# Attention scores from two float32r parts in 50-row stacks, one head in each half of the array's rows, and a mask that VectorE adds

## The chip, the cores and the metric

The kernel runs on one core of a Trainium2 chip. The metric is the device time of one execution in microseconds (us); less is better.

## The reference

One layer: causal attention of 16 heads of width 16 on x of 16 x 1024 x 256, a projection, a residual and a layernorm, then a linear layer whose input is rounded to fp8 steps, a residual and a second layernorm. Both dense weights of the attention are scaled by a spectral norm. What matters here is the middle:

```python
qkv = sn_dense(batch, W_qkv, u_qkv, sigma_qkv)
q, k, v = jnp.split(qkv, 3, axis=-1)          # 16 heads of 16
att = jnp.einsum('bhqd,bhkd->bhqk', q, k) * scale
att = jnp.where(causal[None, None] == 0, big_neg, att)
att = jax.nn.softmax(att, axis=-1)
x = jnp.einsum('bhqk,bhkd->bhqd', att, v)
x = _layernorm(batch + sn_dense(x, W_proj, u_proj, sigma_proj))
```

## The kernel before

Four blocks run one after another. `weights_block` scales the weights. `project_block` (L250) makes q, k and v and stores them to HBM scratch. `attend_block` (L559) does the attention. `finish_block` (L881) does the projection, the norms and the linear layer.

**Projection.** The loop runs over 32 halves of 512 rows. For each of NG = 4 groups of four heads, TensorE multiplies q and k together (L334, f32, two matmuls of 512 columns into `qk_ps[g % 2]`). The result is split into three bf16 parts whose sum is the f32 value: ScalarE rounds the first (L379), VectorE takes it from the result (`left`, L396), ScalarE rounds the second (L381), GpSimd takes that from `left` for the third (L417). TensorE may write `qk_ps` again once `left` is ready (L332). SyncE stores the parts (L289) and v (L292).

**Attention.** A unit of work is a group: one batch element and four heads, all 1024 queries and keys. There are 64. Sixteen-wide heads leave most rows of the array empty, so each head has a stack of ROWS = 96 rows: six pairs of parts (`Q_PARTS`, `K_PARTS`), whose products summed give q.k at f32 accuracy in one bf16 matmul. Three more rows (STACK = 99) carry minus the row maximum, again as three bf16 parts, against rows of ones in the k stack, so that the scores come out with the maximum taken off. `load_stacks` (L544) loads a group's stacks by 12 DMAs of 128 KB.

For every group TensorE computes the scores twice. Once as "max" jobs (`MAXIMA`, L454): blocks of 128 queries against up to 512 keys into one of RING = 3 PSUM banks, followed for a block on the diagonal by a matmul (L730) of the identity with `W["causal"]` that adds the mask; VectorE reduces the bank (L797). A job of 128 keys takes four heads, one of 256 keys two heads, the others one: 38 jobs per group, 22 with a mask. Then "split" (GpSimd, L866 to L873) cuts the maxima into three bf16 parts, "shift" (TensorE L738, VectorE L811, SyncE L651) transposes them and moves them into the q stack. The second time as "scores" (L687), keys by queries, in 12 steps of two pairs of heads (512, 384, 256 or 128 columns). ScalarE takes exp of each pair (L764), GpSimd zeroes what lies above the diagonal (L850), and "values" (L707) multiplies by v and by ones, in f32, four heads side by side in the array's columns. "evacuate" (ScalarE L772) and "out" (TensorE L745, VectorE L815 and L820, SyncE L658) transpose, divide and store.

**Order.** All engines walk the same list of events, made by `group_events` (L500): the maxima of group u + 1 are laid between the scores and values of group u, in proportion to estimated costs (L507). Each engine is strictly in order, so a wait of TensorE for a free ring bank (L716) holds the scores behind it. The prologue runs group 0's maxima alone; then a hardware loop of 15 iterations runs four groups each, and an epilogue ends with a group that has no maxima beside it.

## Time and profile before

| | us |
|---|---|
| median of 3 runs (lowest, highest) | 2962.72 (2961.14, 2963.59) |
| the profiled execution: span from first to last instruction | 2961.2 |
| projection | 28 to 400 |
| attention | 424 to 2530 |
| finish | 2530 to 2961 |

The profile is of one execution. Its span, 2961.2 us, leaves 1.5 us to the median of the runs, which also have what lies around the span. The busy times of an engine are sums over its instructions; matmuls overlap in the array and their ends are modelled, so that a TensorE at 90% need not be at its peak, and starts are the better measure of its pace. The granted clock of TensorE (PEclk) is a share of 2.4 GHz.

### The profile page before, as it was taken

Reading aid. Unit: us, or ns where it says so; the run is one execution under the profiler, and the core shown is the slowest. Engines: PE = TensorE matmul, PEld = TensorE weight load, DVE = VectorE, ACT = ScalarE, POOL = GpSimd, SP = SyncE. Lnnn points to the kernel's source line nnn. Section 1 sums busy time; section 2 is a strip of 40 time slices with the busy share of each in tenths; the row PEclk is TensorE's granted clock in tenths of the full one; section 3 lists DMA queues with packets and bytes.
Section 4 is the critical chain, followed back from the end, with each engine's and each line's share of the span. In section 5 each row is a group of like instructions: output and inputs, shape, how many; then the busy total and the mean of one; then the engine's idle time right before and its main releaser. Section 6 shows DMA issues by size and latency. Waiting matters only on the chain. (4 is left out here: it accounts for less than half of the span.)

```text
span 2961.2 us, 62282 instructions
## 1 busy us (share of the span) xinstructions
PE 2630.4 (89%) x17940; PEld 1248.0 (42%) x17940; DVE 2098.1 (71%) x3947; ACT 1607.9 (54%) x2213; POOL 885.2 (30%) x1491
## 2 busy tenths in 40 slices
PE   6999969988989898988989898988989899766765
PEld 3555534433434343433434343433434344455554
DVE  3444448867768686867768686867768688399997
ACT  2444436655656565655656565655656566444443
POOL 2434322222222222222222222222222222266675
PEclk9999979999999999999999999999999999899998
DMA  4666675445444454445444454445445452234442
GB/s 137 228 231 229 230 166 70 67 61 76 59 61 67 61 75 60 67 62 76 59 61 68 62 74 61 67 62 75 61 59 70 61 73 37 77 128 127 130 141 83
DMA packets 266284, 275.55 MB, mean 93 GB/s; under 512 B 87329, under 2 KB 204194, under 8 KB 266018
## 3 DMA queue, kind: packets, MB, share of 16 engines
q1 hardware_dynamic: 249122, 255.15, 45.6%
q10 hardware_dynamic: 16896, 16.78, 1.6%
q8 instruction: 176, 2.88, 0.4%
q14 instruction: 90, 0.74, 0.1%
HBM read 169.61 MB, written 100.66 MB: 91 GB/s over the span
## 5 line engine op out<-in xcount | busy, mean ns | idle before, releaser
L764 ACT ACTIVATE a_probs<-a_s 128x1024 f32<-128x1024 f32 (+3 forms) x1536 | 1218.1, 810 | 840.8 <-PE a_s L687 823.3
L797 DVE TENSOR_REDUCE a_neg_part<-a_ring 128x1 f32<-128x512 f32 (+3 forms) x1728 | 1044.3, 660 | 193.2 <-PE a_ring L723 122.6
L687 PE MATMUL a_s<-a_q,a_k 99*128 99x512 bf16 (+3 forms) x3072 | 773.4, 334 | 137.2 <-issue 135.8
L723 PE MATMUL a_ring<-a_k,a_q 96*128 96x512 bf16 (+3 forms) x3072 | 809.3, 334 | 25.1 <-PEq L277 23.9
L850 POOL TENSOR_SCALAR_AFFINE_SELECT a_probs<-a_probs 128x512 f32<-128x512 f32 x512 | 324.8, 634 | 1542.6 <-ACT a_probs L764 1542.6
L707 PE MATMUL a_pv<-a_probs,a_v 128*32 128x512 f32 (+3 forms) x6144 | 660.6, 502 | 0.5 <-POOL a_probs L850 0.3
L797 DVE TENSOR_REDUCE a_neg_max<-a_ring 128x1 f32<-128x384 f32 (+3 forms) x704 | 410.1, 633 | 236.3 <-PE a_ring L730 195.5
L687 PEld LDWEIGHTS a_s<-a_q,a_k 99*128 99x128 bf16 x3072 | 226.7, 98 | 713.1 <-ACT a_probs L764 428.9
L723 PEld LDWEIGHTS a_ring<-a_k,a_q 96*128 96x128 bf16 x3072 | 281.8, 99 | 335.2 <-DVE a_neg_part L797 81.4
L730 PE MATMUL a_ring<-w_causal,w_ident_b 128*128 128x128 bf16 (+2 forms) x1408 | 354.2, 252 | 0.0
L334 PE MATMUL p_qkp<-p_xt,w_qk 128*128 128x512 f32 x512 | 233.1, 605 | 0.9 <-DVE p_xt L389 0.9
L417 POOL TENSOR_TENSOR p_parts<-p_left,p_parts 128x512 bf16<-128x512 f32 x128 | 148.1, 1157 | 226.7 <-ACT p_parts L381 226.7
L396 DVE TENSOR_TENSOR p_left<-p_qkp,p_parts 128x512 f32<-128x512 f32 x128 | 88.6, 692 | 171.6 <-ACT p_parts L379 171.6
L707 PEld LDWEIGHTS a_pv<-a_probs,a_v 128*32 128x32 f32 x6144 | 121.6, 108 | 209.0 <-issue 140.9
L730 PEld LDWEIGHTS a_ring<-w_causal,w_ident_b 128*128 128x128 bf16 x1408 | 140.6, 100 | 26.9
L334 PEld LDWEIGHTS p_qkp<-p_xt,w_qk 128*128 128x128 f32 x512 | 92.5, 191 | 122.7 <-issue 78.6
L381 ACT ACTIVATE p_parts<-p_left 128x512 bf16<-128x512 f32 x128 | 80.6, 630 | 99.7 <-DVE p_left L396 99.7
L379 ACT ACTIVATE p_parts<-p_qkp 128x512 bf16<-128x512 f32 x128 | 74.6, 583 | 104.7 <-PE p_qkp L334 104.7
L1025 ACT ACTIVATE f_scaled<-f_x,w_inv_input_scale 128x1024 f32<-128x1024 f32 x32 | 36.8, 1149 | 171.8 <-DVE f_x L1078 171.8
L987 PE MATMUL f_projps<-w_proj,f_ot 128*128 128x256 f32 x512 | 119.5, 388 | 5.1 <-DVE f_y L1071 3.6
L344 PE MATMUL p_vp<-w_v,p_xt 128*128 128x256 f32 x512 | 115.8, 379 | 0.0
L1078 DVE TENSOR_SCALAR f_x<-f_y,f_mv,f_rstd 128x256 f32<-128x256 f32 x128 | 102.6, 861 | 9.2 <-POOL f_rstd L1113 7.4
(102 smaller groups left out, 1959.6 us busy)
## 6 DMA issues: line engine op xcount, KB each, us to landing
scratch_qk<-p_parts SPq DMA_DIRECT2D x96, 512.0 KB, 3.6
a_k<-scratch_qk SPq DMA_DIRECT2D x384, 128.0 KB, 6.4
a_q<-scratch_qk SPq DMA_DIRECT2D x384, 128.0 KB, 6.8
p_x<-L_attn_batch SPq DMA_DIRECT2D x32, 512.0 KB, 5.0
scratch_v<-p_v SPq DMA_DIRECT2D x32, 512.0 KB, 5.1
a_vin<-scratch_v SPq DMA_DIRECT2D x64, 256.0 KB, 9.2
scratch_out<-a_out_n SPq DMA_DIRECT2D x128, 128.0 KB, 2.3
f_x<-L_attn_batch SPq DMA_DIRECT2D x32, 512.0 KB, 3.3
```

The costliest lines, as they stand in the source:

```text
L334: last = nc.tensor.matmul(qk_ps[g % 2][:], W["qk"][:, c, g, :], x_t[h][:, c, :], start=c == 0, stop=c == KC - 1)
L344: last = nc.tensor.matmul(v_ps[i][:, t % 2, :], x_t[h][:, c, t * P:(t + 1) * P], W["v"][:, c, :], start=c == 0, stop=c == KC - 1)
L417: nc.gpsimd.tensor_tensor(parts[h][:, 2, g, :], left[g % 2][:], parts[h][:, 1, g, :], ALU.subtract).then_inc(lo_ready, 1)
L687: last = nc.tensor.matmul(s_ps[pair][:, i, 0:cols], k_stack[buf][0:STACK, h, kt * P:(kt + 1) * P], q_stack[buf][0:STACK, h, first:first + ...
L707: last = nc.tensor.matmul(pv_ps[32 * h:32 * h + 32, at:at + cols], v_ones[u % 2][:, kt, h, :], probs[s % PROBS][:, h, 0:cols], start=kt == ...
L723: last = nc.tensor.matmul(bank[:, h * n:(h + 1) * n], q_stack[buf][0:ROWS, h0 + h, qt * P:(qt + 1) * P], k_stack[buf][0:ROWS, h0 + h, k0:k ...
L730: last = nc.tensor.matmul(diagonals, W["ident_b"][:], W["causal"][:].unsqueeze(1).to_broadcast([P, heads, P]), start=False, stop=True)
L764: nc.scalar.activation(probs[s % PROBS][:, 2 * pair:2 * pair + 2, 0:cols], s_ps[pair][:, :, 0:cols], ACT.Exp, scale=SCALE).then_inc(exp_do ...
L797: nc.vector.tensor_reduce(to, bank[:, 0:heads * n].rearrange("p (h k) -> p h k", h=heads), AX.X, ALU.max, negate=True).then_inc(ring_free, 1)
L850: nc.gpsimd.affine_select(out=block_, in_=block_, compare_op=ALU.is_ge, fill=0.0, base=0, pattern=[[0, HG], [1, P]], channel_multiplier=-1 ...
L987: last = nc.tensor.matmul(proj_ps[:, t, :], o_t[h][:, c, t * P:(t + 1) * P], W["proj"][:, c, :], start=c == 0, stop=c == KC - 1)
L1078: last = nc.vector.tensor_scalar(x1[h][:, t, :], y1[h][:, t, :], mean_var[0][:, t, 0:1], rstd[0][:, t:t + 1], ALU.subtract, ALU.mult)
```

## The change

- `project_block` makes two parts instead of three, of type float32r: ScalarE writes the first, VectorE the second straight into `parts`. GpSimd has no work in the block; `left` and the second ScalarE pass are gone. The scratch tensor has 2 parts of 4 bytes instead of 3 of 2.
- The stack of a head has three pairs of parts (48 rows) and two shift rows (50). Even heads lie in partitions 0 to 49, odd heads in 64 to 113 (`side_rows`), so that a matmul of a head uses one half of the array's rows. A stack's DMAs are again 12 of 128 KB, with rows of 4 KB instead of 2 KB.
- The mask matmul is gone. `W["causal"]` is a 128 x 512 f32 tile, and VectorE does add-and-max (`tensor_tensor_reduce`) for each head of a masked block; unmasked blocks keep `tensor_reduce`. A job of 128 keys now takes one head, so there are 44 jobs per group; those of 256 keys take heads (0, 2) and (1, 3).
- The split has two steps on GpSimd instead of four; the shift's transposes are f32; the shift's copy on VectorE is 8 x 512 f32 instead of 12 x 512 bf16.
- The k stack's extra rows hold -1, written by 16 DMAs at the block's start instead of four ScalarE passes. VectorE's wait for a ring bank becomes `wait_apart`, a wait with a semaphore increment behind it.
- The places of the shift and out jobs in `job_list` and the jobs' costs are adapted.

```diff
-Q_PARTS = (0, 0, 0, 1, 1, 2)
-K_PARTS = (0, 1, 2, 0, 1, 0)
+Q_PARTS = (0, 0, 1)
+K_PARTS = (0, 1, 0)
 ROWS = len(Q_PARTS) * HD
-STACK = ROWS + 3
+STACK = ROWS + 2
+SIDES = 2
+SIDE = P // SIDES
+SLOTS = HG // SIDES
+def side_rows(h, first, last):
+    at = SIDE * (h % SIDES)
+    return slice(at + first, at + last)
...
-        parts = [m.sb(f"p_parts{h}", [P, 3, NG, HALF], BF16) for h in range(2)]
+        parts = [m.sb(f"p_parts{h}", [P, 2, NG, HALF], FP32R) for h in range(2)]
...
-                        wait_past(pe, left_ready, NG * n + g - 1)
+                        wait_past(pe, lo_ready, NG * n + g - 1)
...
                         nc.scalar.activation(parts[h][:, 0, g, :], qk_ps[g % 2][:], ACT.Copy).then_inc(hi_ready, 1)
-                        act.wait_ge(left_ready, NG * n + g + 1)
-                        nc.scalar.activation(parts[h][:, 1, g, :], left[g % 2][:], ACT.Copy).then_inc(mid_ready, 1)
...
+                        nc.vector.tensor_tensor(parts[h][:, 1, g, :], qk_ps[g % 2][:],
+                                                parts[h][:, 0, g, :].bitcast(FP32), ALU.subtract
+                                                ).then_inc(lo_ready, 1)
...
-            per = min(HG, HALF // n)
-            out += [(qt, h, per, k0, n) for h in range(0, HG, per)]
+            if n == 2 * P:
+                out += [(qt, (0, 2), k0, n), (qt, (1, 3), k0, n)]
+            else:
+                out += [(qt, (h,), k0, n) for h in range(HG)]
...
-    out.insert(23, ("out", 0, 0))
-    out.insert(MAXIMA_HALF + 3, ("shift", 1, 0))
+    out.insert(26, ("out", 0, 0))
+    out.insert(MAXIMA_HALF + 4, ("shift", 1, 0))
     out.insert(10, ("out", -1, 1))
-    out.insert(3, ("shift", 0, 1))
+    out.insert(4, ("shift", 0, 1))
...
-    cost = {"max": lambda i: MAXIMA[i][2] * MAXIMA[i][4] + 64, "out": lambda c: 700, "shift": lambda c: 350}
+    cost = {"max": lambda i: len(MAXIMA[i][1]) * (MAXIMA[i][3] + 64), "out": lambda c: 700, "shift": lambda c: 350}
...
+                sp.wait_ge(minus_ready, 1)
+                for i in range(NG):
+                    for h in range(HG):
+                        ones_rows = k_stack[i][side_rows(h, ROWS, STACK), h // SIDES, :]
+                        sp.dma_start(ones_rows.bitcast(FP32), minus_ones[:]).then_inc(k_ones_ready, 16)
...
                             last = nc.tensor.matmul(s_ps[pair][:, i, 0:cols],
-                                                    k_stack[buf][0:STACK, h, kt * P:(kt + 1) * P],
-                                                    q_stack[buf][0:STACK, h, first:first + cols],
+                                                    k_stack[buf][rows, slot, kt * P:(kt + 1) * P],
+                                                    q_stack[buf][rows, slot, first:first + cols],
                                                     start=True, stop=True)
...
-                        if masked:
-
-                            diagonals = bank[:, 0:heads * n].rearrange("p (h k) -> p h k", h=heads)[:, :, n - P:n]
-                            last = nc.tensor.matmul(diagonals, W["ident_b"][:],
-                                                    W["causal"][:].unsqueeze(1).to_broadcast([P, heads, P]),
-                                                    start=False, stop=True)
...
+                            if k0 + n == (qt + 1) * P:
+                                last = nc.vector.tensor_tensor_reduce(
+                                    out=masked[e[3] % RING][:, i * n:(i + 1) * n], in0=scores, in1=W["causal"][:, HALF - n:HALF], scale=1.0,
+                                    scalar=MASKED, op0=ALU.add, op1=ALU.max, accum_out=to[:, h:h + 1])
+                            else:
+                                last = nc.vector.tensor_reduce(to[:, h:h + 1], scores, AX.X, ALU.max)
+                        last.then_inc(ring_free, 1)
```

## Rows read from the trace of the kernel before

**Rows 1.** The page, its part of busy times, the whole kernel.
```profile
PE 2630.4 (89%) x17940; PEld 1248.0 (42%) x17940; DVE 2098.1 (71%) x3947; ACT 1607.9 (54%) x2213; POOL 885.2 (30%) x1491
```

**Rows 2.** Busy time by stretch: length, then PE, PEld, DVE, ACT, POOL, clock, DMA.
```profile
28.00:394.00 366.00, 362.00 (x1260) 213.27 (x1260) 149.13 (x220) 160.01 (x284) 144.42 (x125) 0.99 0.66 222
394.00:2530.00 2136.00, 1973.42 (x14622) 798.77 (x14622) 1581.98 (x2881) 1269.92 (x1655) 475.40 (x1090) 0.95 0.47 66
2530.00:2961.00 431.00, 286.99 (x2040) 231.02 (x2038) 353.44 (x804) 177.68 (x274) 262.65 (x261) 0.96 0.37 118
```

**Rows 3.** TensorE's timeline at two successive back edges: start us, us, instruction, idle before.
```profile
1140.88 1.03 PE L687 MATMUL a_s<-a_q,a_k 99*128 99x512 bf16 x2 [9.64 <-issue]
...
1274.08 1.03 PE L687 MATMUL a_s<-a_q,a_k 99*128 99x512 bf16 x2 [9.76 <-issue]
```

**Rows 4.** The timeline, one step of attention, TensorE.
```profile
1200.82 0.38 PE L723 MATMUL a_ring<-a_k,a_q 96*128 96x512 bf16 x1
1201.04 0.22 PE L730 MATMUL a_ring<-w_causal,w_ident_b 128*128 128x128 bf16 x1
1201.19 1.06 PE L707 MATMUL a_pv<-a_probs,a_v 128*32 128x512 f32 x8
...
1202.19 0.28 PE L687 MATMUL a_s<-a_q,a_k 99*128 99x128 bf16 x2
```

**Rows 5.** TensorE's timeline, four transposes of f32 tiles, 128 columns each.
```profile
1211.55 0.61 PE L745 MATMUL a_ring<-w_ident,a_out_t 128*128 128x128 f32 x4
```

**Rows 6.** VectorE's timeline, eight maxima jobs in a row.
```profile
1216.85 4.86 DVE L797 TENSOR_REDUCE a_neg_part<-a_ring 128x1 f32<-128x512 f32 x8
```

**Rows 7.** Groups by form, VectorE, attention: count | busy us, mean ns | idle before.
```profile
L797 DVE TENSOR_REDUCE a_neg_part<-a_ring 128x1 f32<-128x512 f32 x1280 | 814.6, 681 | 146.1 <-PE a_ring L723 122.6 <-PE a_ring L730 23.5
L811 DVE COPY a_shift_t<-a_ring 12x512 bf16<-12x512 bf16 x128 | 52.7, 412 | 72.4 <-PE a_ring L738 72.3
```

**Rows 8.** VectorE's timeline, the weights block's multiply-and-add operations.
```profile
11.30 0.96 DVE L203 CUSTOM_DVE_ANT_0 product<-qkv_raw,u_qkv 128x768 f32<-128x768 f32 x1
12.19 0.08 DVE L203 DVE_READ_ACCUMULATOR2_ANT wu<- 128x1 f32 x1
12.31 0.43 DVE L203 CUSTOM_DVE_ANT_0 product<-proj_raw,u_proj 128x256 f32<-128x256 f32 x1
12.66 0.08 DVE L203 DVE_READ_ACCUMULATOR2_ANT wu<- 128x1 f32 x1
12.78 0.42 DVE L203 CUSTOM_DVE_ANT_0 product<-proj_raw,u_proj 128x256 f32<-128x256 f32 x1
```

**Rows 9.** Groups of the whole kernel: the mask matmuls, three weight loads, an f32 copy.
```profile
L723 PEld LDWEIGHTS a_ring<-a_k,a_q 96*128 96x128 bf16 x3072 | 281.8, 99 | 335.2 <-DVE a_neg_part L797 81.4 <-issue 44.4 <-DVE a_shift_t L811 16.4
L730 PE MATMUL a_ring<-w_causal,w_ident_b 128*128 128x128 bf16 (+2 forms) x1408 | 354.2, 252 | 0.0
L745 PEld LDWEIGHTS a_ring<-w_ident,a_out_t 128*128 128x128 f32 x512 | 59.2, 141 | 13.5 <-issue 1.0
L334 PEld LDWEIGHTS p_qkp<-p_xt,w_qk 128*128 128x128 f32 x512 | 92.5, 191 | 122.7 <-issue 78.6 <-DVE p_left L396 42.5
L389 DVE COPY p_xt<-p_xtp 128x512 f32<-128x512 f32 x32 | 21.8, 681 | 5.7 <-PE p_xtp L323 5.7
```

**Rows 10.** Busy time by stretch: the prologue of attention, where maxima run alone.
```profile
424.00:450.00 26.00, 24.52 (x88) 8.68 (x86) 23.91 (x42) 15.47 (x6) 2.76 (x11) 0.57 0.54 66
```

**Rows 11.** Waits in attention, in total us, times, longest.
```profile
PEld a_ring L723 <- DVE a_neg_part L797: 81.4, 275, 0.7
```

**Rows 12.** The timeline of the projection, one group of q and k and its neighbours.
```profile
50.73 0.58 ACT L379 ACTIVATE p_parts<-p_qkp 128x512 bf16<-128x512 f32 x1
51.34 0.69 DVE L396 TENSOR_TENSOR p_left<-p_qkp,p_parts 128x512 f32<-128x512 f32 x1 [1.18 <-ACT p_parts L379]
52.06 0.63 ACT L381 ACTIVATE p_parts<-p_left 128x512 bf16<-128x512 f32 x1 [0.76 <-DVE p_left L396]
52.60 0.58 ACT L379 ACTIVATE p_parts<-p_qkp 128x512 bf16<-128x512 f32 x1
```

More of the change, by code:

```diff
@@ L18 @@
 FP32 = mybir.dt.float32
+FP32R = mybir.dt.float32r
 BF16 = mybir.dt.bfloat16
@@ L287, in store @@
                     sp.wait_ge(lo_ready, NG * (n + 1))
-                    for part in range(3):
+                    for part in range(2):
                         sp.dma_start(S["qk"][bass.ds(b, 1), :, part, :, cols].rearrange("a g r n -> r (a g) n"),
-                                     parts[h][:, part]).then_inc(stored[h], 16)
+                                     parts[h][:, part].bitcast(FP32)).then_inc(stored[h], 16)
                     sp.wait_ge(v_copied, 2 * n + 2)
@@ L409, in _ @@
                 copy_v(2 * nb - 1, nb - 1, 1)
-            @block.gpsimd
-            def _(pool):
-                def half(n, b, h):
-                    wait_past(pool, stored[h], stores * b + 16)
-                    for g in range(NG):
-                        pool.wait_ge(mid_ready, NG * n + g + 1)
-                        nc.gpsimd.tensor_tensor(parts[h][:, 2, g, :], left[g % 2][:], parts[h][:, 1, g, :],
-                                                ALU.subtract).then_inc(lo_ready, 1)
-                over_halves(pool, half)
 STEPS = [(c, kt) for c in range(2) for kt in range(HT * (c + 1))]
@@ L520, in lay_jobs @@
                 break
-            todo.pop(0)
-            jobs_spent += cost[kind](x)
-            if not missing:
-                out.append((kind, u + du, x))
+            for kind, du, x in todo[:1 + (kind == "max")]:
+                todo.pop(0)
+                jobs_spent += cost[kind](x)
+                if not missing:
+                    out.append((kind, u + du, x))
     for s in range(NS):
@@ L546, in load_stacks @@
     for r in range(len(Q_PARTS)):
-        rows = slice(r * HD, (r + 1) * HD)
         for stack, part, first in ((T["k_stack"], K_PARTS[r], GD), (T["q_stack"], Q_PARTS[r], 0)):
             src = S["qk"][bass.ds(b, 1), g, part, first:first + GD, :]
-            eng.dma_start(stack[g][rows, :, :], src.rearrange("a (h d) n -> (a d) h n", h=HG)
-                          ).then_inc(T["stack_loaded"][g], 16)
+            src = src.rearrange("a (s y d) n -> y (a d) s n", y=SIDES, d=HD)
+            for side in range(SIDES):
+                eng.dma_start(stack[g][side_rows(side, r * HD, (r + 1) * HD), :, :].bitcast(FP32), src[side]
+                              ).then_inc(T["stack_loaded"][g], 16)
 def load_v(eng, S, T, b, g):
@@ L719, in handle @@
                             pe.wait_ge(stack_loaded[buf], stack_load * (it + u // NG + 1))
-                        qt, h0, heads, k0, n = MAXIMA[x]
-                        masked = k0 + n == (qt + 1) * P
-                        for h in range(heads):
-                            last = nc.tensor.matmul(bank[:, h * n:(h + 1) * n],
-                                                    q_stack[buf][0:ROWS, h0 + h, qt * P:(qt + 1) * P],
-                                                    k_stack[buf][0:ROWS, h0 + h, k0:k0 + n],
-                                                    start=h == 0, stop=h == heads - 1 and not masked)
@@ L727, in handle @@
-                        if masked:
-                            diagonals = bank[:, 0:heads * n].rearrange("p (h k) -> p h k", h=heads)[:, :, n - P:n]
-                            last = nc.tensor.matmul(diagonals, W["ident_b"][:],
-                                                    W["causal"][:].unsqueeze(1).to_broadcast([P, heads, P]),
-                                                    start=False, stop=True)
+                        qt, heads, k0, n = MAXIMA[x]
+                        for i, h in enumerate(heads):
+                            rows, slot = side_rows(h, 0, ROWS), h // SIDES
+                            last = nc.tensor.matmul(bank[:, i * n:(i + 1) * n],
+                                                    q_stack[buf][rows, slot, qt * P:(qt + 1) * P],
+                                                    k_stack[buf][rows, slot, k0:k0 + n],
+                                                    start=i == 0, stop=i == len(heads) - 1)
@@ L788, in handle @@
                         bank = ring[e[3] % RING]
-                        dve.wait_ge(ring_full, number + 1)
+                        if kind == "max" and MAXIMA[x][0] == 0 and not start_of_all:
+                            dve.wait_ge(split_step, 2 * (2 * group - 1))
+                        wait_apart(dve, seen, ring_full, number + 1)
                     if kind == "max":
-                        qt, h0, heads, k0, n = MAXIMA[x]
-                        if qt == 0 and not start_of_all:
-                            dve.wait_ge(split_step, 4 * (2 * group - 1))
@@ L795, in handle @@
[L795 to L798 removed]
+                        qt, heads, k0, n = MAXIMA[x]
+                        to = row_max[:, qt] if qt < HT else row_part[:, k0 // HALF, qt - HT]
@@ new lines, in handle @@
+                        for i, h in enumerate(heads):
+                            scores = bank[:, i * n:(i + 1) * n]
+                            if k0 + n == (qt + 1) * P:
[4 more added lines that the diff above has]
+                                last = nc.vector.tensor_reduce(to[:, h:h + 1], scores, AX.X, ALU.max)
@@ L853, in handle @@
                     if kind == "split":
-                        steps = 4 * (2 * group + x)
+                        steps = 2 * (2 * group + x)
                         if not start_of_all:
```

85 lines of the change are left out of this document (37 added, 48 removed).

## The prediction, made before the changed kernel was run

> **What bounds the kernel now.** I read the page's busy times first [rows 1]: TensorE 89%, VectorE 71%, ScalarE 54%. That is a mean over stages, so the busy times by stretch come next [rows 2]: projection 366 us, attention 2136 us, finish 431 us. The change touches the first two. In both TensorE is busy nearly throughout, at a granted clock near 1.0 of 2.4 GHz. In attention VectorE is busy 1582 us, 24.7 us for each of the 64 groups.
>
> The timeline at the loop's back edges tells what a group costs [rows 3]. Four groups take 1274.08 - 1140.88 = 133.2 us, and 9.7 us of that TensorE stands still at the edge, waiting for nothing the profile shows. So a group costs 30.9 us of work, and VectorE could do its share in 24.7: TensorE is the bound. Its pace, from starts: 512 bf16 columns take 0.22 us (1200.82 to 1201.04, [rows 4]), a column per clock at 2.4 GHz. Per group scores have 4 x 4608 = 18432 columns (7.7 us), maxima the same (7.7), 22 masks (1408/64, [rows 9]) 4096 (1.7). Values in f32 take 8 records of 512 columns in about 0.85 us (1.06 less the tail that runs past the last record); by columns 7.7 us per group. Transposes of f32 take (0.61 - 0.27)/3 = 0.11 us for 128 columns, two clocks a column [rows 5]; out is 8 of them (0.9), shift in bf16 8 at half that (0.45). Sum 26.2 us. Around values the array loses time: the mask of 0.05 us started at 1201.04, values at 1201.19, the next scores at 1202.19 after 0.85 us of columns: 0.24 us in and out, 12 times a group, 2.9 us. That makes 29.1 of 30.9; the rest is a slow clock after the edge and waits, of which TensorE's for a ring bank are small (81.4 us, [rows 11]).
>
> **Part by part: TensorE in attention.** The masks go: -1.7 us and nothing in their place there. Scores and maxima become float32r matmuls in half the rows. The trace has neither float32r nor half-row matmuls. Bounds of the column rate are bf16 (one clock, [rows 4]) and the f32 transposes (two clocks, [rows 5]); a true f32 matmul, in two records of two clocks, is the far end. I take one clock, since the operands are rounded to what the array can multiply at once, which is the reason for splitting them in two parts. Whether two heads' matmuls run side by side: values do so for four column strips [rows 4], which is the nearest row; scores alternate halves and write different banks, so I take 3.8 us for scores, and for maxima, which are broken up by ring waits, 3.8 to 7.7. Weight loads: 96 per group, 99 ns each in bf16, 141 or 191 ns in f32 [rows 9]; if f32 loads set the pace, scores and maxima take at least 96 x 0.141 = 13.5 us instead of 7.7 to 11.5. The shift's transposes in f32 cost +0.45, and shift and out are now changes of shape too: 16 x 0.24 = 3.8 instead of 2.9. Sum: (7.7 to 13.5) + 7.7 + 0.9 + 0.9 + 3.8 = 21.0 to 26.8 us, against 29.1. TensorE falls behind VectorE as the bound, so what it saves beyond that is worth nothing.
>
> On the column rate the Trainium skill (FP8 and Floating Point Precision, TensorE Precision Notes) sets a reduced-precision reading of f32, cut to 22 bits, against true FP32 with four passes; no row here shows float32r. Against the change speaks the Trainium skill's TensorE: Matmul & The Clock Gate, Weight-path perf modes: the fast weight load is on only for other types than FP32. The trace agrees for f32 (141 and 191 ns against 99); by that rule the loads take the 13.5 us bound above.
>
> **VectorE in attention.** Now 30 reduces of 512 columns and 8 of 384. Eight in a row take 4.86 us, so one costs (4.86 - 0.68)/7 = 0.60 us from start to start [rows 6, 7], and one of 384 0.46: 21.6 us. After: 16 reduces of 512 stay (9.6 us), and 32 add-and-max follow, 8 each of 128, 256, 384 and 512 columns. The nearest rows are the weights block's multiply-and-add of the same operation [rows 8]: 768 columns to the next start 12.31 - 11.30 = 1.01 us, 256 columns 0.47, so N x 1.05 ns + 0.20, with the accumulator's read of 0.08 in it. Each of these waits for the one before, which not all will; without that wait I put the constant at 0.17. The sum over 10240 columns is 10.7 us + 32 x (0.17 to 0.20) = 16.1 to 17.1. The maxima cost 25.7 to 26.7 instead of 21.6. The two shift copies go from 0.41 to 0.68 each (as the f32 copy, [rows 7, 9]), +0.5. Six more jobs and a semaphore increment after each wait I price at zero to 0.03 us x 44 = 1.3. VectorE goes from 24.7 to between 28.7 (24.7 + 4.1, less overlap of neighbours) and 31.6; I take 29.2, near the low end, since 24.7 counts the overlapping ends as busy.
>
> **What is late next.** VectorE. It idles only when three banks (about 2 us of jobs) are empty. The prologue is the stretch where VectorE alone set the pace: busy 23.9 of 26 us [rows 10]. In the loop, TensorE goes off for values (1.1 us) and a pair of scores (0.3) between jobs; three jobs of 512 cover that, three of 128 (1.0 us) do not. I take 1.3 us a group, with bounds 0 and 4. So a group costs 30.5 us. At the back edge VectorE drains the ring and then waits; I take 9.5 us lost. An iteration is 4 x 30.5 + 9.5 = 131.5 us against 133.2; over 63/4 = 15.75 of them -27 us.
>
> **The rest.** Projection: ScalarE, VectorE, ScalarE follow each other in a ring of 52.60 - 50.73 = 1.87 us per group [rows 12], and TensorE has 8 x 0.213 = 1.71. Without the second pass TensorE's own columns are left, 0.16 us less for each of four groups, at most 0.64 us per half; the first groups of a half find both banks free and don't wait today, so I take a third of it: -0.2 us x 32 = -7 us (bounds 0 and -20). A half then has 6.8 us of q and k, 0.9 of transposes and 3.4 of v, 11.1 us. GpSimd's part vanishes from beside it. The stores grow from 2.0 to 2.5 MB a half; with a DMA share of 0.66 at 222 GB/s [rows 2] and 3.0 MB in 11.1 us, it stays under 0.9, hidden; in the tail before attention, where nothing covers them, 1 MB more costs 2 us (bounds -5 to +5, the rows being longer). The prologue's maxima are VectorE's: +4 us. The 16 DMAs of -1 stand in SyncE's queue ahead of the first shift DMAs and stack loads, some 7 us at 0.4 us of issue, an estimate; the prologue of 22 us hides them, since the first scores come after it. The split is two steps shorter, off the path. Stack loads have the same count and bytes.
>
> Sum: 2961.2 - 27 - 7 + 2 + 4 = 2933; with 1.5 us to the median, 2935 us.
>
> **The rivals.**
> - VectorE becomes a worse bound than TensorE was (slower). Its place is the maxima jobs; its price the add-and-max's constant, the extra semaphores and gaps when the ring runs dry. It decides when a group costs more than 30.9 us, 0.4 above my value. With 31.6 + 2 = 33.6 us an iteration is 143.9: +169, less 1, some 3130 us at worst; the middle 3040. For it: 0.4 us is less than either unknown. Against it: maxima in a row ran without gaps [rows 6].
> - A clean gain: adds at the low price, no gaps. 28.7 us a group, iteration 124.3, -140 - 1: 2822 us.
> - float32r streams at two clocks a column. TensorE: scores 7.7, maxima 7.7 to 15.4, values 7.7, rest 5.6: 28.7 to 36.4, with waits some 33: iteration 141.7, +134: 3096 us. At true f32's rate over 4000.
> - The halves do not run side by side. TensorE: 7.7 + 7.7 + 7.7 + 5.6 = 28.7, or with f32 loads on the path over 30: two engines near their bounds, about 31.5 us, iteration 135.5, +36: 2998 us.
> - The clock falls as TensorE idles. In the prologue, maxima alone had 0.57 [rows 10], in the finish at two thirds busy 0.96 [rows 2]. If a third of attention ran at 1.2 GHz, TensorE's 25 us would be 33 and iterations 141: about 3085 us.
>
> The last is weighed by the Trainium skill as well (TensorE: Matmul & The Clock Gate, A second HAM failure mode): short idles between groups of matmuls can make the clock swing. The trace agrees only in the prologue.
>
> **How the numbers follow.** Forecast (a group at 29.5 to 30.7 us) 0.30, clean gain 0.20, VectorE's worse bound 0.22, slower float32r 0.12, no pairing 0.08, clock 0.08. The measurement can tell about 0.2%, 6 us. Faster by more: nearly all of the first two, 0.49. Slower by more: 0.43. Between, 0.08. The forecast's own range is 2870 to 2950. For 8 in 10 the range reaches to the clean gain's 2810 and to 3140, leaving out the true f32 rate and the ends of the rest.
>
> **What would show it.** Starts of an add-and-max of 512 columns 0.72 us apart, VectorE over 90% busy between back edges; matmuls of two heads of a pair starting within 0.15 us; iterations of 131.5 us; ring waits of TensorE well above 81 us; halves of 11.1 us in the projection. It is wrong if 512 float32r columns take over 0.3 us, if the granted clock in the loop is under 0.9, or if VectorE still waits for TensorE as long as it does now (146 us at its largest group, [rows 7]).

## The result, and the profile of the changed kernel

| | before | after |
|---|---|---|
| median, us (lowest, highest) | 2962.72 (2961.14, 2964.75) | 3497.51 (3451.03, 3542.25) |
| profiled execution, span | 2961.2 | 3534.1 |

Two of the five runs after (3535.88 us, which is the profiled one, and 3542.25) lie over 1.5% above the fastest, so the ratio and every difference below go by the other three, mean 3472 us, and for the other kernels too by the runs within 1.5% of their fastest. The ratio is 1.172, 95% interval 1.166 to 1.178, the loss 509 us. The forecast was 2935 us, range 2810 to 3140: the wrong sign, and outside the range. The five runs spread over 2.6%, where those of the kernel before lie within 0.2%. The page after, its busy times, the slices of TensorE and its clock, and the costliest groups:

```profile
PE 3070.7 (87%) x16532; PEld 1489.5 (42%) x16532; DVE 2258.4 (64%) x6635; ACT 1530.3 (43%) x2081; POOL 673.0 (19%) x1108
...
PE   7999799898989898988889888889898989867675
...
PEclk9999776766676667676767688877666666889998
...
L797 DVE CUSTOM_DVE_ANT_0 a_masked<-a_ring,w_causal 128x128 f32<-128x128 f32 (+3 forms) x2048 | 919.4, 487 | 440.1 <-PE a_ring L731 417.4
L731 PE MATMUL a_ring<-a_k,a_q 48*128 48x512 f32 (+3 forms) x3072 | 950.4, 474 | 222.1 <-DVE a_row_part L801 67.7
...
L731 PEld LDWEIGHTS a_ring<-a_k,a_q 48*128 48x128 f32 x3072 | 513.1, 243 | 547.3 <-DVE a_row_part L801 196.1
```

Beside [rows 1], VectorE has 160 us more work and a smaller share: it did not become the bound. The clock row falls where attention begins and comes back where it ends. Busy time by stretch (the columns of [rows 2]):

```profile
28.00:394.00 366.00, 361.37 (x1276) 219.47 (x1277) 151.01 (x223) 93.90 (x161) 0.00 (x0) 0.98 0.76 268
394.00:450.00 56.00, 35.85 (x106) 19.41 (x108) 31.95 (x113) 5.14 (x7) 5.18 (x11) 0.54 0.58 146
450.00:3000.00 2550.00, 2287.03 (x12528) 975.40 (x12530) 1640.04 (x5239) 1198.04 (x1566) 384.16 (x784) 0.72 0.31 51
3100.00:3534.00 434.00, 289.14 (x2056) 233.36 (x2052) 353.69 (x804) 178.38 (x276) 263.01 (x261) 0.95 0.35 117
```

Projection and finish are as before; the loss is all in attention, where the granted clock is 0.72 after 0.95. The clock has two levels, 2.4 and 1.2 GHz, so 0.72 is 56% of the time at 1.2. Part of one step of attention at the upper level, from the timeline (TensorE, its loads and VectorE), and TensorE at one back edge:

```profile
1503.16 0.39 PE L695 MATMUL a_s<-a_q,a_k 50*128 50x256 f32 x2
1503.27 0.19 PEld L731 LDWEIGHTS a_ring<-a_k,a_q 48*128 48x128 f32 x2
1503.38 0.40 PE L731 MATMUL a_ring<-a_k,a_q 48*128 48x512 f32 x2
...
1503.97 0.69 DVE L797 CUSTOM_DVE_ANT_0 a_masked<-a_ring,w_causal 128x512 f32<-128x512 f32 x1 [0.49 <-PE a_ring L731]
1504.59 0.08 DVE L797 DVE_READ_ACCUMULATOR2_ANT a_row_part<- 128x1 f32 x1
1504.59 0.69 DVE L797 CUSTOM_DVE_ANT_0 a_masked<-a_ring,w_causal 128x512 f32<-128x512 f32 x1
...
1677.61 0.80 PE L695 MATMUL a_s<-a_q,a_k 50*128 50x512 f32 x2 [3.75 <-issue]
```

Three readings. Scores of 256 columns start at 1503.16 and the load behind them at 1503.27, the matmul at 1503.38: here the load does not overlap the stream ahead and stands in the open for 0.11 us. That is not so at every place: behind the pair of 512 columns at 1503.38 the next scores start at 1503.62, 0.24 us later, 0.03 more than 512 columns take. Two add-and-max of 512 columns start 0.62 us apart, with the accumulator's read in it. And TensorE's stop at this back edge is 3.75 us, not 9.7.

For comparisons I use one more number, from the busy times between 500 and 2500 us: the us per group are 2000 us x (TensorE's instructions per group) / (those recorded in that stretch). Before: 2000 x 230 / 13919 = 33.0. After: 2000 x 208 / 9872 = 42.1, from the profiled run, which is 64 us longer than the 3472 (about 1 us per group). A few records can be missing, so it is good to about 2%; the groups of before are 133.2 / 4 = 33.3 by [rows 3].

### The profile page after: what moved, and what is told of

Read it like the earlier page. It is cut to its first block and busy times, and to the rows that moved or that the text cites. A ratio compares the mean times of both kernels' runs of the same rounds, so it can differ in the third digit from the quotient of the medians.

```text
span 3534.1 us, 64744 instructions
## 1 busy us (share of the span) xinstructions
PE 3070.7 (87%) x16532; PEld 1489.5 (42%) x16532; DVE 2258.4 (64%) x6635; ACT 1530.3 (43%) x2081; POOL 673.0 (19%) x1108
## 3 DMA queue, kind: packets, MB, share of 16 engines
q8 instruction: 160, 2.62, 0.3%
## 5 line engine op out<-in xcount | busy, mean ns | idle before, releaser
L797 DVE CUSTOM_DVE_ANT_0 a_masked<-a_ring,w_causal 128x128 f32<-128x128 f32 (+3 forms) x2048 | 919.4, 487 | 440.1 <-PE a_ring L731 417.4
L731 PE MATMUL a_ring<-a_k,a_q 48*128 48x512 f32 (+3 forms) x3072 | 950.4, 474 | 222.1 <-DVE a_row_part L801 67.7
L715 PE MATMUL a_pv<-a_probs,a_v 128*32 128x512 f32 (+3 forms) x6144 | 899.1, 668 | 0.3 <-POOL a_probs L853 0.3
L695 PE MATMUL a_s<-a_q,a_k 50*128 50x512 f32 (+3 forms) x3072 | 816.3, 507 | 40.7 <-issue 39.1
L801 DVE TENSOR_REDUCE a_row_part<-a_ring 128x1 f32<-128x512 f32 x1024 | 647.4, 684 | 293.5 <-PE a_ring L731 290.9
L731 PEld LDWEIGHTS a_ring<-a_k,a_q 48*128 48x128 f32 x3072 | 513.1, 243 | 547.3 <-DVE a_row_part L801 196.1
L695 PEld LDWEIGHTS a_s<-a_q,a_k 50*128 50x128 f32 x3072 | 386.4, 244 | 779.4 <-issue 523.8
L400 DVE TENSOR_TENSOR p_parts<-p_qkp,p_parts 128x512 fp32r<-128x512 f32 x128 | 88.5, 691 | 155.4 <-ACT p_parts L387 155.4
L815 DVE CAST a_shift_t<-a_ring 8x512 fp32r<-8x512 f32 x128 | 86.9, 679 | 106.5 <-PE a_ring L741 91.7
L747 PE MATMUL a_ring<-w_ident,a_out_t 128*128 128x128 f32 x512 | 125.2, 391 | 28.6 <-ACT a_out_t L774 28.6
```

Source lines behind the costliest of these rows:

```text
L400: nc.vector.tensor_tensor(parts[h][:, 1, g, :], qk_ps[g % 2][:], parts[h][:, 0, g, :].bitcast(FP32), ALU.subtract).then_inc(lo_ready, 1)
L695: last = nc.tensor.matmul(s_ps[pair][:, i, 0:cols], k_stack[buf][rows, slot, kt * P:(kt + 1) * P], q_stack[buf][rows, slot, first:first + ...
L715: last = nc.tensor.matmul(pv_ps[32 * h:32 * h + 32, at:at + cols], v_ones[u % 2][:, kt, h, :], probs[s % PROBS][:, h, 0:cols], start=kt == ...
L731: last = nc.tensor.matmul(bank[:, i * n:(i + 1) * n], q_stack[buf][rows, slot, qt * P:(qt + 1) * P], k_stack[buf][rows, slot, k0:k0 + n], ...
L747: last = nc.tensor.transpose(bank[:, t * P:(t + 1) * P], out_t[x][:, t * P:(t + 1) * P], W["ident"][:])
L797: last = nc.vector.tensor_tensor_reduce(out=masked[e[3] % RING][:, i * n:(i + 1) * n], in0=scores, in1=W["causal"][:, HALF - n:HALF], scal ...
```

## The experiments

**What the side-by-side pairs give.** Pairs of scores take heads of the same half of the array.

```diff
-                            h = 2 * pair + i
+                            h = pair + 2 * i
```

> The changed kernel, with the two heads of a pair of scores taken from the same half of the array's rows (heads 0 and 2, then 1 and 3), so that they can't run side by side. Theory A (TensorE has too little work for its clock: granted 0.72 in attention, the loop swings between its two levels): the array is busy longer, the clock rises, the time stays or falls, 3350 to 3500 us. Theory B (VectorE's add-and-max sets the pace and holds TensorE): no change, 3500 us within 1%. Theory C (float32r matmuls are slow themselves): 3.8 to 7.7 us more for each of 64 groups, 3740 us or more.

3855.93 us (3821.55 to 3890.32); clock 0.65 between 500 and 2500 us (after: 0.73), 47.6 us per group. The time rose by 349 us (3821.55 against 3472). Pairing is real: in the changed kernel the second head of a pair starts 3 ns behind the first in the median, 30 ns on average. It is worth more than the pair's 3.8 us of columns a group (243 us), and the clock went down with it. Theories A and B missed; C had the time (3740 us or more), though not for its reason, since the clock moved.

**More TensorE work.** Every matmul of scores is issued twice.

```diff
+                            for _ in range(2):
+                                last = nc.tensor.matmul(s_ps[pair][:, i, 0:cols],
...
```

> The changed kernel, with every scores matmul issued twice into the same place (the second overwrites the first; the result is the same). Theory A: the added work keeps the clock up and the kernel gets faster although TensorE does more: 3100 to 3350 us, granted clock over 0.85. Theory B: TensorE's extra work hides behind VectorE or adds a little: 3500 to 3600 us at the same clock. Theory C: 48 more matmuls a group, 3750 us or more.

3422.83 us (3413.30 to 3432.35), ratio 1.155 (1.147 to 1.162): 48 matmuls a group more, and 49 us less than 3472. The gain is small, but the two intervals lie apart (1.147 to 1.162, 1.166 to 1.178). Its row stands with others below; its clock is 0.86, as theory A had it, and its time is over A's 3100 to 3350. That the clock is a cause, and no by-product of a kernel that is slow for another reason, rests on this run: work was added, nothing taken away.

**Scores and maxima both twice** (the same edit at the maxima as well).

> The changed kernel with every scores and every maxima matmul issued twice (result the same). If the low clock is what costs (theory A), the clock goes to 0.95 and the time stays under 3500 although 96 matmuls a group are added. If the loads and changes of shape cost the time at either clock, every added matmul shows with its load and stream: 3600 us or more even at a high clock.

3589.65 us, ratio 1.212 (1.206 to 1.217), clock 0.92: with 96 matmuls more the clock is nearly whole, and the work itself costs the time: 117 us over 3472, where theory A had under 3500.

**The mask back on TensorE**, the rest of the change kept.

```diff
-                            if k0 + n == (qt + 1) * P:
-                                last = nc.vector.tensor_tensor_reduce(
...
+                        if k0 + n == (qt + 1) * P:
...
+                            last = nc.tensor.matmul(diagonals, W["ident_b"][:],
...
```

> The changed kernel with one part undone: the mask is again a bf16 matmul of the whole array (22 becomes 28 jobs with a mask, 4096 columns a group), and VectorE reduces every block with the plain reduce. Everything else stays (float32r, halves, 44 jobs). Theory A: more array work, clock over 0.8, 3150 to 3400 us. Theory B: VectorE has 5 us less a group and is no bound: under 3150 us. Theory C: no better than 3450 us.

4321.42 us (4259.84 to 4383.00), clock 0.60. Theories A and B missed by far; C, no better than 3450, holds. 28 small matmuls a group of full height among half-height ones cost 788 us (4259.84 against 3472). From a maxima matmul to the mask behind it took on average 293 ns at the upper clock and 507 at the lower; in the kernel before it took 168 at the upper. With half-height stacks VectorE's mask is by far the cheaper of the two; what it costs against no mask comes below.

**VectorE's mask alone**, in the kernel before.

```diff
-                        if masked:
...
-                            last = nc.tensor.matmul(diagonals, W["ident_b"][:],
...
+                        if k0 + n == (qt + 1) * P:
+                            for i in range(heads):
+                                last = nc.vector.tensor_tensor_reduce(
...
```

> The kernel before with one part of the change: VectorE adds the mask with add-and-max and the mask matmuls go; six bf16 pairs, 99-row stacks and 38 jobs stay. Theory A: TensorE keeps 27 us of work in a group and its clock (0.93 or more); VectorE has 29 us: 2900 to 3050 us. Theory B: VectorE's work is the same as in the changed kernel, so the time comes near it: 3300 us or more. Theory C says under 2960, since only the mask matmuls are gone.

2950.10 us, ratio 0.995 (0.993 to 0.997), clock 0.95, 32.7 us per group: a small gain. VectorE affords the adds.

**No mask for the maxima at all** in the changed kernel (plain reductions everywhere).

```diff
-                            if k0 + n == (qt + 1) * P:
+                            if False:
```

> The changed kernel with the plain reduce everywhere: the mask of the maxima is left out (the row maximum is then taken over masked keys too). It takes VectorE's add-and-max away, some 3 us a group. Theory B (VectorE counts): 190 us less, 3300. Theory A or H: within 1.5% of 3500, and slightly slower if TensorE's clock follows its waits.

3371.44 us, ratio 1.138 (1.126 to 1.150), clock 0.78. All 32 add-and-max gone for reductions give back 101 of the 509 us. It lies between the theories (3300, and within 1.5% of 3500): in the changed kernel VectorE's mask costs time, and the clock is a little higher without it.

**Layout and type taken apart.** Two kernels keep all of the change but one thing: bf16 parts in the same halves, and float32r in whole-height stacks (two heads' rows in one matmul, whose result is the sum of both heads' scores, so other values are computed). A third has both.

```diff
-        parts = [m.sb(f"p_parts{h}", [P, 2, NG, HALF], FP32R) for h in range(2)]
+        parts = [m.sb(f"p_parts{h}", [P, 2, NG, HALF], BF16) for h in range(2)]
...
```

> The changed kernel with bf16 in place of float32r in the parts, stacks and shift rows (two bf16 parts, so less accurate, and DMAs of half the bytes); halves, pairs, jobs and add-and-max stay. In the changed kernel a weight load for a half begins only when the half's matmul has streamed, 0.11 us that no matmul covers. If float32r's type causes that (theory F), the loads hide again and the clock rises: 2900 to 3150 us. If the halves cause it (theory H), the same gaps and the same low clock: 3350 to 3550 us.

```diff
-SIDE = P // SIDES
+SIDE = ROWS
...
-                            rows, slot = side_rows(h, 0, STACK), h // SIDES
+                            rows, slot = slice(0, SIDES * STACK), h // SIDES
```

> The changed kernel with both sides' stacks in one contraction: scores of 100 rows and maxima of 96, float32r, in the whole array. Each matmul then sums the products of two heads, so the values are other ones; number, columns and type of the matmuls stay, and nothing runs side by side. Theory H: the weight loads hide as they do for the 99-row bf16 stacks, no change of shape for shift and out, the array's rows are full and the clock is back over 0.9: 2900 to 3050 us. Theory F: loads of float32r stay in the open, 96 x 0.11 = 10 us a group more than in theory H: 3400 us or more.

> The changed kernel with bf16 parts and both sides in one contraction of the whole array (96 and 100 rows; sums of two heads, so other values): the fourth of a square with the changed kernel (float32r, halves: 3498), bf16 in halves (3051) and float32r in whole rows (3292). If type and halves each cost on their own: clock 0.95 and 2940 to 2990 us, 300 us under float32r in whole rows, by 96 open stretches of 0.07 us a group (430 us at most). If the 44 jobs and add-and-max cost something themselves: 3040 us or more.

| us (clock; us per group) | halves | whole height |
|---|---|---|
| float32r | 3472 (0.73; 42.1) | 3292.22 (0.95; 38.5) |
| bf16 | 3051.02 (0.88; 34.9) | 3065.34 (0.98; 34.9) |

The float32r kernels' ratios are 1.172 and 1.111 (1.108 to 1.114), the bf16 ones' 1.030 (1.027 to 1.033) and 1.035 (1.032 to 1.038). Halves cost nothing in bf16 and 180 us in float32r; float32r costs 227 us at whole height and 421 in halves. At whole height nothing runs side by side, so a step to halves is the gain of the pairs less what the lower clock takes. Of the expectations, theory F holds for bf16 in halves (under 3150). Float32r at whole height lies between theory H (up to 3050) and theory F (from 3400), with H's clock and F's open loads. Bf16 at whole height is in the case where the 44 jobs and add-and-max cost something themselves (3040 or more). The loads at whole height, from the groups of the float32r and the bf16 kernel, whose other lines are the same:

```profile
L697 PEld LDWEIGHTS a_s<-a_q,a_k 100*128 100x128 f32 x3072 | 526.1, 195 | 598.9 <-ACT a_probs L768 381.4
```

```profile
L697 PEld LDWEIGHTS a_s<-a_q,a_k 100*128 100x128 bf16 x3072 | 233.0, 98 | 652.2 <-ACT a_probs L768 354.1
```

A load takes 195 ns for 98. In bf16 it is hidden, and the two heads of a pair start on average 168 ns apart; in float32r 234. So 66 ns of such a load are in the open. If all were like it and none fell beside a wait, that would be 96 x 64 x 0.066 = 405 us, an estimate; 227 are seen.

**Half height and a slow clock, with bf16 and no idle time.** Two kernels from the one before, with three of its six pairs of parts (part of the products is left out), so that stacks have 48 and 51 rows, all in the first half of the array: the mask on TensorE, and on VectorE.

```diff
-Q_PARTS = (0, 0, 0, 1, 1, 2)
-K_PARTS = (0, 1, 2, 0, 1, 0)
+Q_PARTS = (0, 0, 1)
+K_PARTS = (0, 1, 0)
```

> The kernel before with three pairs of bf16 parts: 48 product rows and 51 with the shift, all heads in the first half of the array's rows, one after another; mask on TensorE as before (less accurate scores). Theory R: clock under 0.8 and 3200 us or more. Theory I: clock 0.9 or more; the mask matmuls now change the array's shape 22 times a group (and back), at 0.1 to 0.24 us each 3 to 10 us a group: 3150 to 3600 us with the loss in the gaps between the masks and their neighbours.

> Three bf16 pairs in 51 rows, every head in the first half of the array's rows, one after another, as in the last kernel but one, with the mask on VectorE: no change of shape between scores and maxima, the same bf16 matmuls as the kernel of 99 rows with VectorE's mask (2950 us, clock 0.95), but in half of the rows. If the changes of shape pull the clock down (theory S): clock 0.9 or more, 2950 to 3050 us. If half the rows do (theory R): clock under 0.8 and over 3300 us, with every step at the longer spacing and no new gaps.

4325.74 us (ratio 1.460, 1.450 to 1.469) and 4028.13 us (3992.05 to 4064.22), with the same columns and fewer rows to multiply than before. The busy times of the second between 500 and 2500 us (the columns of [rows 2]), then of the changed kernel, of its scores issued twice, of bf16 in halves, and of the kernel before with VectorE's mask:

```profile
500.00:2500.00 2000.00, 1992.55 (x8388) 586.34 (x8381) 1082.45 (x3508) 823.50 (x1048) 297.57 (x686) 0.55 0.18 28
```

```profile
500.00:2500.00 2000.00, 1787.55 (x9872) 763.07 (x9871) 1291.93 (x4126) 943.18 (x1234) 302.60 (x617) 0.73 0.32 52
```

```profile
500.00:2500.00 2000.00, 1811.07 (x12557) 922.62 (x12558) 1329.76 (x4265) 989.43 (x1275) 312.49 (x637) 0.86 0.33 54
```

```profile
500.00:2500.00 2000.00, 1652.43 (x11930) 490.63 (x11930) 1542.33 (x4987) 1130.06 (x1493) 367.21 (x746) 0.88 0.15 40
```

```profile
500.00:2500.00 2000.00, 1827.72 (x12709) 667.79 (x12710) 1569.55 (x5315) 1204.23 (x1589) 454.50 (x1038) 0.95 0.47 66
```

TensorE is busy 1992.55 of 2000 us and gets 0.55. Ends of matmuls are modelled, but the starts say the same: at the lower level, from a maxima matmul of 512 columns to the next took 427 ns in the median, a column per clock at 1.2 GHz. Idle time cannot be what takes the clock away here; nor can float32r, nor a change of height for a mask, which this kernel does not have. What is left against the kernel with VectorE's mask and clock 0.95 is the height of the stacks, and with it the changes of height around values, shift and out, which use more rows; no run tells these two apart. Nor does idle time order the others: bf16 in halves has TensorE busy 1652.43 of 2000 us at a clock of 0.88, the changed kernel 1787.55 at 0.73. Where the same half-height work is spread over both halves the clock is higher: 0.65 with pairs in one half, 0.73 with pairs side by side, 0.88 with the same in bf16, whose loads are hidden.

**67 rows**, four of the six pairs of parts (maxima have 64 rows, scores 67).

```diff
-Q_PARTS = (0, 0, 0, 1, 1, 2)
-K_PARTS = (0, 1, 2, 0, 1, 0)
+Q_PARTS = (0, 0, 1, 1)
+K_PARTS = (0, 1, 0, 1)
```

> The kernel before with four pairs of bf16 parts instead of six: 64 product rows and 67 with the shift, still the whole array, same matmuls, columns, order (less accurate scores). If the share of the array's rows that a matmul uses decides TensorE's clock (theory R), the granted clock in attention falls from 0.96 to 0.9 or less, 3050 us or more. If only idle time decides it (theory I), nothing changes: 2955 to 2970 us (a few us less, since fewer stack DMAs stand at the start of attention).

3604.93 us (3559.44 to 3650.43), clock 0.83. It was meant to tell how the time goes with the number of rows and did not: 64 rows are a half and 67 are not, so it changed the array's shape between maxima and scores, and maxima and masks. From scores to maxima, and from maxima to a mask, it took 261 and 262 ns on average at the upper clock, where the kernel before has 169 and 168 over the same columns. A change between half and whole height costs some 0.1 us each time.

**The job list of 44**, in the kernel before with VectorE's mask.

```diff
-            per = min(HG, HALF // n)
+            per = 2 if n == 2 * P else 1
...
```

> The kernel before with the mask on VectorE (2950 us) and, besides, the change's job list: 128-key blocks as four jobs of one head, 44 jobs in the change's places; 99-row bf16 stacks stay. If the finer jobs are what holds bf16 in whole rows at 3065: 3030 to 3080 us with more waits of TensorE for the ring. If not: within 15 us of 2950, and the rest lies in the order of heads, the f32 shift or the loads.

3142.49 us, ratio 1.060 (1.055 to 1.066), 192 us more than without it, and above the 3030 to 3080 expected. Waits between 500 and 2500 us (total, times, longest), this kernel and the one with 38 jobs:

```profile
DVE a_masked L796 <- PE a_ring L726: 368.3, 500, 8.1
```

```profile
DVE a_masked L796 <- PE a_ring L726: 227.2, 189, 11.3
```

A bank of the ring now often holds one job of 128 columns, so three banks hold less work ahead of VectorE, and at masked blocks it waits 500 times instead of 189. (That this is the reason is read from the waits; the places of shift and out moved with the list and were not tried alone.) The prediction had named such gaps and priced them at 1.3 us a group; the job list costs 192 / 64 = 3.0 in all.

**Versions that keep what is good.** The kernel before with VectorE's mask only where a job has one or two heads; jobs of 128 keys keep four heads, one mask matmul and one reduction. First from 384 keys (with 3 * P in the line shown), then from 256 on:

```diff
-                        masked = k0 + n == (qt + 1) * P
+                        masked = k0 + n == (qt + 1) * P and not n >= 2 * P
```

> The kernel before with the mask added by VectorE only in the 16 jobs per group of one head with 384 or 512 keys, where add-and-max measured 0.48 and 0.61 us against 0.46 and 0.60 of the reduce; the 6 jobs of two or four heads keep the mask matmul. TensorE is the bound and loses 16 x 128 columns, 0.85 us a group: 2910 us (2895 to 2930). If VectorE's pace counts after all: 2950 or more.

> As the last, with the four jobs of two heads and 256 keys also on VectorE: TensorE 0.4 us a group less, VectorE 0.4 to 0.5 more. If TensorE is still the only bound: 27 us under the last kernel. If the two balance: the same within 5 us.

2931.19 us, ratio 0.989 (0.987 to 0.991), and 2925.34 us, 0.987 (0.985 to 0.989). The first gained 31 us over its kernel before (2962.10) where some 52 were expected; the second gained 6 more, close to the case of two engines in balance.

**The back edge.** The changed kernel stops for 2.3 to 4.0 us at its edges, the one before for 9 to 10 us at each. Two versions of the last kernel move the loads of stacks that SyncE issues at the edge: behind the scores that start the iteration, and behind the shift DMAs of its first group.

```diff
-                                sp.wait_ge(scores_ready, 2 * NS * (NG * it + u - 1) + 1)
+                                at_edge = int(u == 1)
+                                sp.wait_ge(scores_ready, 2 * NS * (NG * it + u - 1 + at_edge) + 1)
```

> The 256-key mask split (2925 us) with one wait moved: for the first group of each loop iteration SyncE waits for this group's first scores before it issues the twelve stack loads, instead of issuing them right ahead of the back edge. In the changed kernel, with loads of 4 KB rows, the 10 us stop of TensorE at the back edge is 4 us or not to be seen. If the stop is TensorE's next instructions standing behind the stack loads in the DMA engines: the stop falls to 4 to 5 us, 14 x 5 = 70 us less, 2855 us. If the stop belongs to the edge: 2925 us and 10 us at every edge.

2972.50 us, ratio 1.003 (1.002 to 1.005), where 2855 or 2925 was expected. The stop fell to 3.6 to 4.2 us at every edge, about as expected, and a new wait of 5.5 to 5.9 us (the last 7.9) came some 17 us later, at 15 places, since the shift DMAs stood behind 13 loads in SyncE's queue:

```profile
PE a_s L694 <- DMA a_q<-a_shift_t: 87.7, 15, 7.9
```

```diff
-                        if u >= 0 and not (isinstance(it, int) and it == loops and ahead >= NG):
+                        if u >= 0 and u != 1 and not (isinstance(it, int) and it == loops and ahead >= NG):
...
+                        if u == 1 and x == 1:
+                            sp.wait_ge(scores_ready, 2 * NS * NG * it + 1)
+                            load_later_group(3, it)
```

> The best version so far (ratio 0.987) with one change of order: the 12 stack loads and the v load that the group before issues at the loop's back edge are issued one group event later, behind the shift DMAs of the iteration's first group (some 10 us into it). Theory L (the loads that start at the edge keep TensorE's first instructions waiting, and the version that put them 10 us later lost it again because the first group's shift DMAs stood behind them in SyncE's queue): the stop at the edge is 4 to 5 us instead of 10 and no wait of 6 us follows, so 14 edges x 5.5 us = 77 us less than 2925: 2850 us. Rival Q (any place that leaves the edge free puts the 13 loads in the way of something else: the later shift or out DMAs): the stop moves again, and the time is 2925 or above.

2830.39 us (2827.56 to 2840.11), ratio 0.955 (0.953 to 0.956). TensorE at one edge without the move, and at two successive edges with it:

```profile
1388.58 0.61 PE L693 MATMUL a_s<-a_q,a_k 99*128 99x512 bf16 x1 [9.09 <-issue]
```

```profile
976.49 1.03 PE L696 MATMUL a_s<-a_q,a_k 99*128 99x512 bf16 x2 [3.94 <-issue]
1101.77 1.03 PE L696 MATMUL a_s<-a_q,a_k 99*128 99x512 bf16 x2 [3.83 <-issue]
```

An iteration takes 1101.77 - 976.49 = 125.3 us, against 133.2 in the kernel before. The gain over the version without the move is 95 us, more than 14 x 5.5 = 77: the stops that are left are 2.7 to 3.9 us, shorter than assumed.

## Why the prediction was wrong

The loss, in kernels that differ by one step each: 2963 before; VectorE's mask -13 (2950); the job list of 44 +192 (3142); the rest of the change's layout in bf16 and whole height -77 (3065; in it the stops at the edges fall from about 7 to about 3 us, some 55 of the 77); float32r at whole height +227 (3292); halves +180 (3472). The last two steps depend on their order (halves are worth -14 in bf16), so their shares are those of this path.

**"TensorE falls behind VectorE as the bound": the step that failed.** TensorE stayed the bound and went from 33.0 to 42.1 us a group, against the 21.0 to 26.8 of my sum. The columns were right; the clock and the weight loads were not. I summed as if a matmul of half the rows kept the clock at 2.4 GHz. Us per group times the clock gives what a group would take at most if all of it ran at the upper level and stretched with it: 42.1 x 0.73 = 30.7 after, against 33.0 x 0.96 = 31.7 before. In cycles of TensorE the change did save; the clock took back up to 42.1 - 30.7 = 11.4 us a group. That is an upper bound and no share of the loss: bf16 halves and bf16 whole height both take 34.9 us at 0.88 and 0.98, so with more clock other waits are left, and float32r at whole height still takes 3292 us at a clock of 0.95. What the clock alone costs was not measured; the step to halves, where it falls from 0.95 to 0.73, is 180 us with the gain of the pairs already in it. So the failed step has two terms: a clock taken as given, and float32r loads taken as a floor (below). The last rival said this, with a chance of 0.08, a third of attention at 1.2 GHz and iterations of 141 us; it was 56%, and iterations of 171: 4 x 42.1 = 168, and 341.5 for the two between the edges at 1677.61 and 2019.10 us. Its reason was wrong as well: I looked for idle time, and the kernel with 51 rows has none at 0.55. A warning stood in the prologue [rows 10]: the clock was 0.57 with TensorE busy 24.5 of 26 us, which I read as idleness. It does not decide: its matmuls have 96 rows, and five of 512 columns started over 2.62 us (437.18 to 439.80 us), 0.52 each where 1.2 GHz needs 0.43, so TensorE did pause there. The Trainium skill (TensorE: Matmul & The Clock Gate, A second HAM failure mode) names short idles between groups of matmuls. The trace agrees that the clock swings; but with TensorE 99.6% busy at 0.55 the measurement speaks for another cause, and decides.

**The f32 weight loads were a term, sized by the wrong view.** I took 96 x 0.141 us as a floor under scores and maxima, a price that only counts if loads follow each other. They cost what is not hidden, on top of the columns: 0.066 us each at whole height, between 0.03 and 0.11 at the two places of the halves' timeline above. An estimate for a group is 96 x 0.066 = 6.3 us at whole height, of which 227 / 64 = 3.5 are seen. The load itself took 195 ns, as L334's [rows 9], and not 141. The Trainium skill (TensorE: Matmul & The Clock Gate, Weight-path perf modes) has the fast load for types other than FP32; float32r behaved like FP32, by 195 ns against 98. By that rule taken seriously the change had a cost that my forecast left at nothing, since I put VectorE in front of it.

**The jobs gap** was priced at 1.3 us; the job list costs 3.0 (192 us in all), inside my bounds of 0 to 4. By itself it turns the sign.

**The change of shape** that I priced (16 x 0.24) holds in kind: a change between half and whole height costs 0.1 us in each direction. The Trainium skill (TensorEngine Tiling (Array Packing), Key Properties) says that changing the tiling mode drains the array. The trace agrees by these 0.1 us; the page gives no size.

**VectorE's adds** were priced too high: 0.62 us from start to start for 512 columns where I had 0.72, and less wait between them. VectorE over 90% busy did not come true: 65% (1291.93 of 2000).

**The back edge** was kept at 9.5 us and mostly vanished. The two versions with moved loads show that over half of the stop hangs on 13 loads issued at the edge. Why it is short in the changed kernel, whose loads are issued at the same event but with rows of 4 KB, was not taken apart. The length of the rows alone is not the reason: bf16 in the same layout has rows of 2 KB again and stops for 2.8 to 4.0 us. Both layouts have half as many rows in a load as the kernel before.

**Right:** float32r streams one column per clock (a pair of 512 columns to the next start in 0.24 us); heads run side by side; a half of the projection takes 11.20 us (predicted 11.1, before 11.40); the stores stay hidden, DMA share 0.76; VectorE's masks are affordable in the kernel before (-13 us), though they cost 101 us in the changed one. My own signs for being wrong were the right ones: a granted clock under 0.9 in the loop, and VectorE waiting for TensorE longer than now (299.4 + 221.5 = 520.9 us at the maxima between 500 and 2500, to 169.7 + 116.8 + 68.2 = 354.7 before).

## What to carry to other kernels

A matmul with half of the array's rows is not half the work at the same speed: check the granted clock of a stretch with such matmuls before counting columns, above all where two of them do not run side by side all the time. Replace bf16 parts by float32r only where few matmuls follow a weight load closely, since each paid up to 0.07 us more here at whole height, and up to 0.11 in halves; and keep jobs large enough that the ring holds more than a gap of the other engine. And look at what else starts at a stop that "waits for nothing": moving 13 DMA issues behind the shift DMAs was worth 95 us here, the mask on VectorE 13 to 37.

## What the runs showed of the hardware that was not expected

- The clock falls under half-height matmuls with TensorE busy 1992.55 of 2000 us (0.55, for 0.95 at 96 and 99 rows), and adding 48 matmuls a group brought it from 0.73 to 0.86 and the time down by 49 us. Which property of the work the chip goes by is open: rows, how much of the array streams at a time, and changes between half and whole height move together in these runs.
- Float32r weights load in 195 ns for 128 columns (bf16 98), and of the load between two heads of a pair 66 ns do not hide behind the running matmul.
- Add-and-max with its accumulator's read costs VectorE 0.62 us for 512 columns, against 0.60 for a plain reduction [rows 6].
- A back edge's stop was 8 to 10 us with 13 DMA issues beside it and 2.7 to 3.9 us without. Whether the DMAs and the engines' instruction fetch share something was not tried.
